# Shorter normalisation chain, reordered odd steps and a weight block with a place of its own, in a pair-mixing and expert layer on one Trainium2 core

## The chip, the core and the metric

The kernel runs on one core of a Trainium2 chip. The metric is the device time of one execution in microseconds (us). Three executions of the kernel before took 2839.78, 2846.76 and 2856.62 us; the median, 2846.76 us, is what the changed kernel is compared with.

## What is computed

The input x is 512 x 512 tokens of 128 channels, float32. Two residual layers follow each other. Cut to what matters:

```
xn = (x - mean(x)) / sqrt(var(x) + 1e-6)                # over the 128 channels
a  = sigmoid((xn@Wa1 + ba1) * (xn@Wa2 + ba2))           # 16 channels, b alike
g  = sigmoid(xn@Wg + bg)                                # 128 channels
z[i,j,c] = sum_k a[i,k,c] * b[k,j,c]
x  = x + g * (layernorm(z) @ Wz + bz)

t  = x as 262144 tokens;  tn = layernorm(t)
probs = softmax(tn @ gate_w.T + gate_b, over the tokens)  # for each of 64 experts
topv, topi = the 8 best tokens of each expert
pooled[e] = sum_k topv[k,e] * tn[topi[k,e]]
h = gelu([pooled, 1] @ weight1[e]);  o = [h, 1] @ weight2[e]   # 128 -> 512 -> 128
t[topi[k,e]] += topv[k,e] * o[e]
```

## The kernel before

Each engine has a program of its own, and they meet at semaphores. A group is 128 rows i by 8 columns j (1024 tokens, 512 KB); there are 256 groups. There are three parts.

**Pass one** (about 17 to 1050 us of the trace) goes through the 256 groups in chunks of 16; a chunk is one turn of a hardware loop on every engine but TensorE (PE), whose code is written out. VectorE (DVE) takes the statistics of the 8 token tiles of group n (`stats`, L875). After every second group, so in the even steps, it works out mean and root for a pair of groups with 16 columns in a chain of small dependent operations (`norm_op`, L834 to L848, called through `chain`). Each waits for the one before it by the semaphore chain1, whose values are counted from base = pair * CH1. Steps 0 to 12 stand in the even step, one between each two tiles' statistics; step 12 ends the root (L820). Step 13 (L848) multiplies mean and root and stands first in the odd step; it signals norm_ready. GpSimd (POOL) waits for norm_ready and normalises 7 of a group's 8 tiles in place (L524); DVE does the eighth (L919). PE transposes the normalised tiles (L1323) and projects them (L1326). ScalarE (ACT) copies and applies the sigmoid (L663, L667, L672). DVE multiplies two projections of group n - 7 (`product`, L870), ACT writes a and b (L688). ACT's copy L667 waits for the product of two groups before. SyncE (SP) loads x eight groups ahead and stores g.

**Pass two** (about 1143 to 2700 us) goes through the same 256 groups in loops of 8 steps, after 19 blocks of z have been made. In step n DVE multiplies the low half of g with the second projection (L1014, signals gated_low), does a few steps of the root chain in even steps or its last one in odd steps (L820, L825, L827), multiplies the high half (L1022), finds the 8 largest logits of group n - 4 (`V.max`, L1030), waits for y_low, takes the statistics of the first tile (L1035), finds the places of the 8 largest (`V.max_index`, L1045, signals cand_done), in odd steps scales the logits of group n - 3 (L1054, signals logit_ready), takes the other seven tiles' statistics with the root chain between them in even steps, and in even steps takes a block of z (L939). POOL adds the residual to the low half (L590, waits for gated_low, signals y_low) and to the high half (L592, signals y_ready). In steps with u % 4 = 1 POOL then does the sums of two blocks of z (L548, L551), in steps with u % 4 = 3 it normalises a batch of z (L568, L572). ACT's exponential (L752) waits for cand_done; PE's transposes of logits (L1399) wait for logit_ready and for the exponential before.

**The tail** (from about 2720 us): the candidates come back from HBM, the winners are found, 8 rows for each expert are gathered and pooled. The first part of `b_flat` holds weight1 of all experts (`w_sb`), loaded during the last eighth of pass two. PE multiplies with weight1 in eight parts of 8 experts (L1447) and signals h1_done after each; SP waits for h1_done c + 1 and loads weight2 of the same 8 experts over them (L493, four transfers of 512 KB to a part). PE multiplies with weight2 (L1476) in the same order, waiting for w2_in[c] ahead of each part. Ahead of all this, from 2722.8 us, SP issues the loads of the candidates and of the last rows of both weights (L481 to L484), and then waits for mine_ready and send_ready for two small copies.

Of the kernel before, what the change touches and what calls it, by code (L numbers as in the profile page):

```python
# [9 lines left out]
ALU = mybir.AluOpType  # L10
# [4 lines left out]
CZ = 128  # L15
C = 16
E = 64
HID = 512
K = 8
# [12 lines left out]
GT = 8  # L32
# [6 lines left out]
NX1 = 8  # L39
NX = 4  # L40

CH1 = 13
CH2 = 12
CH3 = 12

# [7 lines left out]
def build(nc, x, Wa1, ba1, Wa2, ba2, Wb1, bb1, Wb2, bb2, ln2_g, ln2_b, Wg, bg, Wz, bz,  # L53
# [32 lines left out]
    with ctx:  # L86
# [128 lines left out]
        iota16 = carve(2 * K)  # L215
        base_col = carve(1)
        parity = carve(1).bitcast(U32)


        w_sb = b_flat[:, 0:E * HID].rearrange("p (e h) -> p e h", h=HID)  # L220
# [169 lines left out]
        def _(sp):  # L390
# [91 lines left out]
            for half in range(2):  # L482
                sp.dma_start(w1_last[half * E:(half + 1) * E], weight1[:, CZ, :]).then_inc(last_in, 16)
                sp.dma_start(w2_last[half * E:(half + 1) * E], weight2[:, HID, :]).then_inc(last_in, 16)  # L484
            sp.wait_ge(mine_ready, 1)
            sp.dma_start(pair[0:E, 1], mine[E:2 * E]).then_inc(pair_in, 16)
            sp.wait_ge(send_ready, 1)
            sp.dma_start(got[E:2 * E], send[0:E, 1]).then_inc(got_in, 16)
            for c in range(EC):
                sp.wait_ge(h1_done, c + 1)  # L490
                for q in range(4):
                    e = expert(c * EH, q)
                    sp.dma_start(w_sb[:, e:e + EH].rearrange("p e (g o) -> p e g o", g=4),  # L493
                                 weight2[e:e + EH, 0:HID, :].rearrange("e (p g) o -> p e g o", g=4)
                                 ).then_inc(w2_in[c], 16)
        @block.gpsimd
        def _(pool):
# [17 lines left out]
            def body1(r):  # L515
                for u in range(U1):
                    n = r * U1 + u
                    if not valid(n):
                        continue
                    s, par, i = u % NX1, u // 2 % 2, u % 2 * GT  # L520
                    pool.wait_ge(norm_ready, r * (U1 // 2) + u // 2 + 1)
                    pool.sem_inc(pool_gate, 1)
                    for t in range(GT - 1):
                        norm = G.tensor_scalar(x_in[:, s, t], x_in[:, s, t], norm1[:, par, 0, i + t:i + t + 1],  # L524
                                               norm1[:, par, 1, i + t:i + t + 1], ALU.mult, ALU.add)
                        if t == HT - 1:
                            norm.then_inc(xn_low, 1)
                    norm.then_inc(xn_high, 1)
# [250 lines left out]
        def _(dve):  # L779
# [53 lines left out]
            def norm_op(i, par, base):  # L833

                st, y, mean = st1[:, par], norm1[:, par, 0], norm1[:, par, 1]
                if i > 1:
                    dve.wait_ge(chain1, base + i)
                    dve.sem_inc(dve_gate, 1)
                if i < 3:
                    spread_op(i, st, tmp1, EPS_C, 2).then_inc(chain1, 1)  # L840
                elif i == 3:
                    V.scalar_tensor_tensor(mean, tmp1[:, 0], 0.5, st[:, :, 4], ALU.mult, ALU.add).then_inc(chain1, 1)
                elif i == 4:
                    spread_op(3, st, tmp1, EPS_C, 2).then_inc(chain1, 1)
                elif i < 13:
                    root_op(i - 5, tmp1[:, 1], y, tmp1[:, 3], tmp1[:, 2]).then_inc(chain1, 1)
                else:
                    V.scalar_tensor_tensor(mean, mean, -1.0, y, ALU.mult, ALU.mult).then_inc(norm_ready, 1)  # L848

            def body1(r):  # L850
                for u in range(U1):
                    n = r * U1 + u
                    even = u % 2 == 0
                    cu = u - 2 if even else u - 3
                    b = r * (U1 // 2) + cu // 2
                    chains = valid(b, NPAIR)
                    par = cu // 2 % 2
                    base = b * CH1

                    def chain(*ops):  # L860
                        if chains:
                            for i in ops:
                                norm_op(i, par, base)

                    def product(m, v):
                        if valid(m):
                            dve.wait_ge(p1_ready, 2 * m + 2)
                            since(dve, ab_ready, m)
                            dve.sem_inc(dve_gate, 1)
                            V.tensor_tensor(prod.rearrange("p w t -> p t w"), proj[:, v % 2, :, 2 * C:4 * C],  # L870
                                            proj[:, v % 2, :, 0:2 * C], ALU.mult).then_inc(prod_ready, 1)

                    def stats(t):
                        if valid(n):
                            last = V.bn_stats(st1[:, u // 2 % 2, u % 2 * GT + t], x_in[:, u % NX1, t])  # L875
                            if t == GT - 1:
                                last.then_inc(bn_done, 1)

                    if chains and even:
                        dve.wait_ge(bn_done, 2 * b + 2)  # L880
                        since(dve, xn_high, 2 * b - 2)
                        since(dve, xn_own, 2 * b - 2)
                        dve.sem_inc(dve_gate, 1)
                        chain(0, 1)
                    else:
                        chain(13)
                    if valid(n):
                        dve.wait_ge(x_loaded[u % NX1], (r * (U1 // NX1) + u // NX1 + 1) * 16)
                    stats(0)
                    if even:  # L890
                        chain(2, 3)
                    stats(1)
                    if even:
                        chain(4)
                    stats(2)
                    if even:
                        chain(5)
                    stats(3)
                    if even:
                        chain(6)  # L900
                    product(n - 7, u - 7)
                    if even:
                        chain(7)
                    stats(4)
                    if even:
                        chain(8)
                    stats(5)
                    if even:
                        chain(9)
                    stats(6)  # L910
                    if even:
                        chain(10)
                    stats(7)
                    if even:
                        chain(11)
                    m, v = n - 3, u - 3
                    if valid(m):
                        dve.wait_ge(norm_ready, (r * (U1 // 2) + v // 2) + 1)
                        V.tensor_scalar(x_in[:, v % NX1, GT - 1], x_in[:, v % NX1, GT - 1],  # L919
                                        norm1[:, v // 2 % 2, 0, v % 2 * GT + GT - 1:v % 2 * GT + GT],  # L920
                                        norm1[:, v // 2 % 2, 1, v % 2 * GT + GT - 1:v % 2 * GT + GT],
                                        ALU.mult, ALU.add).then_inc(xn_own, 1)
                    if even:
                        chain(12)

# [57 lines left out]
            def body2(r, h, rr):  # L983
                for u in range(U2):
# [51 lines left out]
                            if t == GT - 1:  # L1036
                                last.then_inc(ybn_done, 1)

                    if bn:
                        dve.wait_ge(y_low, n + 1)  # L1040
                    stats(0)
                    if valid(m):
                        dve.wait_ge(max_done, m + 1)
                        dve.sem_inc(dve_gate, 1)
                        V.max_index(out=place[:, b, s], in_max=cand[:, b, s, 0:K], in_values=psum[:, 6, :]).then_inc(cand_done, 1)  # L1045
                    k, w = n - 3, (u - 3) % U2
                    if u % 2 == 1 and valid(k):
                        dve.wait_ge(l_psum, k + 1)
# [4 lines left out]
                        root = yroot[:, w // 2 % 2, w % 2 * GT:(w % 2 + 1) * GT]  # L1053
                        V.tensor_tensor(logit, psum[:, 4 + w % 2, :].rearrange("p (t e) -> p t e", e=E),  # L1054
                                        root.unsqueeze(2).to_broadcast([P, GT, E]), ALU.mult).then_inc(logit_ready, 1)
                    if u == 2:
                        finish(0)
                    if u == 3:
# [233 lines left out]
        def _(pe):  # L1292
# [176 lines left out]
            for ii in range(16):  # L1469
                if ii % EH == 0:  # L1470
                    pe.wait_ge(w2_in[ii // EH], 64)
                for g in range(4):
                    for q in range(4):
                        e = expert(ii, q)
                        j, i = e // 32, e % 32
                        last = PE.matmul(psum[32 * q:32 * (q + 1), 4, 0:CZ], hidden4[:, g, j, 32 * i:32 * (i + 1)],  # L1476
                                         w_sb[:, e, g * CZ:(g + 1) * CZ], start=(ii == 0 and g == 0),
                                         stop=(ii == 15 and g == 3))
            last.then_inc(o_psum, 1)
            pe.wait_ge(ot_ready, 1)  # L1480
# [32 lines left out]
```

## Time and profile before

| | us |
|---|---|
| median of three runs | 2846.76 |
| the profiled execution | 2845.97 |
| its span, first to last instruction | 2844.3 |
| busy: PE / DVE / POOL / ACT | 2492.0 / 2419.6 / 1833.7 / 1600.7 |

The span lies 1.7 us under the time of its own execution, and that execution 0.8 us under the median. Busy times say how much of the span an engine had work; PE's is modelled and counts a waiting pipeline as work. Three of the views below are lists in order of time: an instruction's start, its duration, engine, line, tile written and tiles read, and in brackets the idle time of the engine ahead of it with what ended it. DVE starts an instruction before the one ahead has ended if the two are independent, so costs are read from start to start.

### The profile page before, as it was taken

How to read it: one execution, taken by the hardware profiler on the slowest of the kernel's cores; microseconds unless marked ns; L12 is line 12 of the kernel's file. 1: busy time of each engine (PE TensorE's matmuls, PEld its weight loads, DVE VectorE, ACT ScalarE, POOL GpSimd, SP SyncE). 2: the span in 40 equal slices, each digit the busy share in tenths (PEclk: the TensorE clock that was granted, in tenths of full speed). 3: DMA queues.
4: the chain of work that ended last, by engine and by line, in shares of the span. 5: the costliest groups of instructions: out<-in, count | busy, mean ns of one | idle time of the engine just before them, and what ended most of it. 6: DMA issues, size and time to landing. Idle time of an engine off the chain costs nothing. (4 is left out here: it accounts for less than half of the span.)

```text
span 2844.3 us, 74908 instructions
## 1 busy us (share of the span) xinstructions
PE 2492.0 (88%) x16595; PEld 2052.9 (72%) x16595; DVE 2419.6 (85%) x9699; ACT 1600.7 (56%) x4096; POOL 1833.7 (64%) x2714
## 2 busy tenths in 40 slices
PE   6999999999999985999999889999899999988816
PEld 5888888888888874677777667777676777766614
DVE  7999999999989971899999899998898899998941
ACT  4877777877777771454554445544444445444410
POOL 5988888888878863665665566655655656554520
PEclk9999999999999998999999999999999999999958
DMA  6888888888888864788887878878878878889916
GB/s 204 279 281 277 275 279 274 273 273 275 280 280 272 282 226 136 269 296 273 290 289 270 277 270 290 291 267 278 269 274 284 276 271 288 280 323 338 334 32 241
DMA packets 276026, 763.60 MB, mean 268 GB/s; under 512 B 45234, under 2 KB 78452, under 8 KB 275572
## 3 DMA queue, kind: packets, MB, share of 16 engines
q1 hardware_dynamic: 246988, 740.20, 77.1%
q10 hardware_dynamic: 28200, 19.35, 2.3%
q8 instruction: 104, 1.70, 0.2%
q14 instruction: 222, 1.82, 0.2%
q0 software_dynamic: 512, 0.53, 0.1%
HBM read 472.00 MB, written 287.97 MB: 267 GB/s over the span
## 5 line engine op out<-in xcount | busy, mean ns | idle before, releaser
L524 POOL TENSOR_SCALAR arena<-arena 128x128 f32<-128x128 f32 x1792 | 855.4, 492 | 194.2 <-DVE arena L848 194.2
L1326 PE MATMUL psum<-w_all,arena 128*128 128x192 f32 x4096 | 921.8, 330 | 0.1
L590 POOL TENSOR_TENSOR arena<-arena 128x512 f32<-128x512 f32 x256 | 326.1, 1274 | 571.0 <-DVE arena L1014 381.4
L1326 PEld LDWEIGHTS psum<-w_all,arena 128*128 128x128 f32 x4096 | 636.8, 196 | 40.8 <-ACT arena L672 0.3
L1323 PE MATMUL psum<-ident,arena 128*128 128x128 f32 x2048 | 573.0, 280 | 67.9 <-ACT arena L672 41.7
L1035 DVE BATCH_NORM_STATS2 arena<-arena 128x6 f32<-128x128 f32 x2048 | 518.3, 283 | 67.7 <-POOL arena L590 65.2
L743 ACT ACTIVATE arena<-psum 128x1024 f32<-128x1024 f32 x256 | 267.0, 1043 | 441.7 <-PE psum L1407 432.3
L875 DVE BATCH_NORM_STATS2 arena<-arena 128x6 f32<-128x128 f32 x2048 | 508.0, 279 | 5.7 <-issue 3.8
L1407 PE MATMUL psum<-w_exp,arena 128*128 128x64 f32 x4096 | 494.1, 275 | 0.0
L1407 PEld LDWEIGHTS psum<-w_exp,arena 128*128 128x128 f32 x4096 | 487.1, 195 | 0.0
L1368 PE MATMUL psum<-arena 64*128 64x512 f32 x1024 | 304.7, 673 | 113.7 <-DVE arena L1022 111.5
L663 ACT ACTIVATE arena<-psum 128x512 f32<-128x512 f32 x512 | 306.6, 599 | 137.7 <-PE psum L1326 129.2
L1323 PEld LDWEIGHTS psum<-ident,arena 128*128 128x128 f32 x2048 | 290.9, 142 | 123.4 <-issue 79.9
L1392 PEld LDWEIGHTS psum<-ident,arena 128*128 128x128 f32 x2048 | 241.2, 146 | 129.2 <-POOL arena L590 39.5
L592 POOL TENSOR_TENSOR arena<-arena 128x512 f32<-128x512 f32 x256 | 324.4, 1267 | 0.0
L1392 PE MATMUL psum<-ident,arena 128*128 128x128 f32 x2048 | 297.7, 286 | 29.7 <-ACT arena L743 14.2
L672 ACT ACTIVATE arena<-psum 128x512 f32<-128x512 f32 x512 | 308.2, 602 | 10.2 <-PE psum L1323 10.2
L1355 PEld LDWEIGHTS psum<-b_flat,arena 128*128 128x128 f32 x1024 | 196.0, 201 | 148.6 <-issue 110.3
L1355 PE MATMUL psum<-b_flat,arena 128*128 (+1 forms) x1024 | 270.5, 411 | 32.4 <-DMA arena<-aT_dram 28.9
L752 ACT ACTIVATE psum<-psum,arena 128x512 f32<-128x512 f32 x256 | 169.5, 662 | 187.2 <-DVE arena L1045 177.1
L736 ACT ACTIVATE arena<-psum,arena 128x64 f32<-128x64 f32 x1024 | 223.7, 329 | 66.8 <-issue 25.3
L667 ACT ACTIVATE arena<-psum 128x256 f32<-128x256 f32 x512 | 197.0, 385 | 75.0 <-DVE arena L870 68.4
(187 smaller groups left out, 3239.3 us busy)
## 6 DMA issues: line engine op xcount, KB each, us to landing
arena<-in_x_dram SPq DMA_DIRECT2D x512, 512.0 KB, 5.1
gate_dram<-arena SPq DMA_DIRECT2D x256, 512.0 KB, 5.8
arena<-gate_dram SPq DMA_DIRECT2D x256, 512.0 KB, 5.7
out_dram<-arena SPq DMA_DIRECT2D x256, 512.0 KB, 3.2
arena<-aT_dram SPq DMA_DIRECT2D x128, 256.0 KB, 5.3
aT_dram<-arena SPq DMA_DIRECT2D x64, 256.0 KB, 2.8
b_flat<-in_L_ffn_weight_dram ACTq DMA_DIRECT2D x64, 256.0 KB, 5.6
b_flat<-in_L_ffn_weight_dram SPq DMA_DIRECT2D x32, 512.0 KB, 11.5
```

The source lines that it names most:

```text
L524: norm = G.tensor_scalar(x_in[:, s, t], x_in[:, s, t], norm1[:, par, 0, i + t:i + t + 1], norm1[:, par, 1, i + t:i + t + 1], ALU.mult, ALU ...
L590: G.tensor_tensor(yg[:, s, 0:HT], yg[:, s, 0:HT], xg[:, s, 0:HT], ALU.add).then_inc(y_low, 1)
L592: G.tensor_tensor(yg[:, s, HT:GT], yg[:, s, HT:GT], xg[:, s, HT:GT], ALU.add).then_inc(y_ready, 1)
L663: A.activation(g_out[:, v % 4, half * HT:(half + 1) * HT].rearrange("p (b t) c -> p b t c", b=2), banks[:, :, :, 4 * C:], ACT.Sigmoid).the ...
L672: A.activation(xT1[:, half], psum[:, half, :], ACT.Copy, bias=1.0).then_inc(xt_ready, 1)
L875: last = V.bn_stats(st1[:, u // 2 % 2, u % 2 * GT + t], x_in[:, u % NX1, t])
L1035: last = V.bn_stats(st2[:, u // 2 % 2, u % 2 * GT + t], yg[:, u % NX, t])
L1323: xt = PE.transpose(psum[:, half, t * P:(t + 1) * P], x_in[:, u % NX1, half * HT + t], ident[:, :])
L1326: pr = PE.matmul(psum[:, 2 + 2 * half + t // 2, at:at + 4 * C + CZ], xT1[:, half, t * P:(t + 1) * P], w_all[:, :], start=True, stop=True)
L1355: last = PE.matmul(psum[:, bank, 0:SLAB], at_in[:, slot, k], ba_all[:, k, c, z_cols(slab)], start=(k == 0), stop=(k == KB - 1))
L1392: last = PE.transpose(psum[:, 2 + t // HT, t % HT * P:(t % HT + 1) * P], yg[:, v % NX, t], ident[:, :])
L1407: last = PE.matmul(psum[:, 4 + v % 2, t * E:(t + 1) * E], yT[:, t * P:(t + 1) * P], w_exp[:, :], start=True, stop=True)
```

## The change

Pass one: the mean is kept with its sign turned (step 3), step 13 of the chain goes, step 12 signals norm_ready itself, and all normalisations add first and multiply then. Pass two: in odd steps the order of DVE's work after `V.max` is logits, index search, wait for y_low and first tile, where it was wait and first tile, index search, logits; even steps stay as they are. Tail: weight2 of the first 8 experts gets a place of its own, 4096 columns in the arena, and is loaded right behind the last rows of the weights, ahead of the wait for mine_ready; the loop of loads starts with part 1.

```diff
-CH1 = 13
+CH1 = 12
+        w2_first = carve(4, EH, HID)
...
+            for q in range(4):
+                e = expert(0, q)
+                sp.dma_start(w2_first[:, q].rearrange("p e (g o) -> p e g o", g=4),
+                             weight2[e:e + EH, 0:HID, :].rearrange("e (p g) o -> p e g o", g=4)
+                             ).then_inc(w2_in[0], 16)
             sp.wait_ge(mine_ready, 1)
...
-            for c in range(EC):
+            for c in range(1, EC):
                 sp.wait_ge(h1_done, c + 1)
...
-                        norm = G.tensor_scalar(x_in[:, s, t], x_in[:, s, t], norm1[:, par, 0, i + t:i + t + 1],
-                                               norm1[:, par, 1, i + t:i + t + 1], ALU.mult, ALU.add)
+                        norm = G.tensor_scalar(x_in[:, s, t], x_in[:, s, t], norm1[:, par, 1, i + t:i + t + 1],
+                                               norm1[:, par, 0, i + t:i + t + 1], ALU.add, ALU.mult)
...
                 elif i == 3:
-                    V.scalar_tensor_tensor(mean, tmp1[:, 0], 0.5, st[:, :, 4], ALU.mult, ALU.add).then_inc(chain1, 1)
+                    V.scalar_tensor_tensor(mean, tmp1[:, 0], -0.5, st[:, :, 4], ALU.mult, ALU.subtract).then_inc(chain1, 1)
                 elif i == 4:
                     spread_op(3, st, tmp1, EPS_C, 2).then_inc(chain1, 1)
-                elif i < 13:
-                    root_op(i - 5, tmp1[:, 1], y, tmp1[:, 3], tmp1[:, 2]).then_inc(chain1, 1)
                 else:
-                    V.scalar_tensor_tensor(mean, mean, -1.0, y, ALU.mult, ALU.mult).then_inc(norm_ready, 1)
+                    root_op(i - 5, tmp1[:, 1], y, tmp1[:, 3], tmp1[:, 2]).then_inc(chain1 if i < 12 else norm_ready, 1)
...
-                    else:
-                        chain(13)
...
-                    if bn:
+                    if bn and u % 2 == 0:
                         dve.wait_ge(y_low, n + 1)
-                    stats(0)
-                    if valid(m):
-                        dve.wait_ge(max_done, m + 1)
-                        dve.sem_inc(dve_gate, 1)
-                        V.max_index(out=place[:, b, s], in_max=cand[:, b, s, 0:K], in_values=psum[:, 6, :]).then_inc(cand_done, 1)
+                    if u % 2 == 0:
+                        stats(0)
                     k, w = n - 3, (u - 3) % U2
                     if u % 2 == 1 and valid(k):
...
                         V.tensor_tensor(logit, psum[:, 4 + w % 2, :].rearrange("p (t e) -> p t e", e=E),
                                         root.unsqueeze(2).to_broadcast([P, GT, E]), ALU.mult).then_inc(logit_ready, 1)
+                    if valid(m):
+                        dve.wait_ge(max_done, m + 1)
+                        dve.sem_inc(dve_gate, 1)
+                        V.max_index(out=place[:, b, s], in_max=cand[:, b, s, 0:K], in_values=psum[:, 6, :]).then_inc(cand_done, 1)
+                    if bn and u % 2 == 1:
+                        dve.wait_ge(y_low, n + 1)
+                    if u % 2 == 1:
+                        stats(0)
...
-                                         w_sb[:, e, g * CZ:(g + 1) * CZ], start=(ii == 0 and g == 0),
+                                         (w2_first[:, q, ii] if ii < EH else w_sb[:, e])[:, g * CZ:(g + 1) * CZ],
+                                         start=(ii == 0 and g == 0),
```

The eighth tile on DVE (L919) is changed in the same way as POOL's.

## Rows read from the trace of the kernel before

**Rows 1.** The head of the page.

```profile
span 2844.3 us, 74908 instructions
```

**Rows 2.** Pass one, one chunk: busy us (and instructions) of PE, PEld, DVE, ACT, POOL; clock, DMA share, GB/s.

```profile
597.00:662.00 65.00, 61.28 (x401) 55.23 (x399) 58.52 (x271) 50.90 (x116) 52.94 (x112) 0.97 0.85 274
```

**Rows 3.** The waits between 200 and 1000 us, of DVE, PE and ACT: us in total, times, longest.

```profile
DVE arena L825 <- issue: 14.3, 6, 2.6
DVE arena L825 <- POOL arena L524: 11.5, 6, 2.1
...
PE psum L1323 <- ACT arena L672: 38.8, 30, 2.9
...
ACT arena L667 <- DVE arena L870: 61.2, 110, 3.0
```

**Rows 4.** DVE in order of time at the end of a chain in pass one.

```profile
616.94 0.16 DVE L820 SCALAR_TENSOR_TENSOR arena<-arena 128x16 f32<-128x16 f32 x1
617.24 0.18 DVE L848 SCALAR_TENSOR_TENSOR arena<-arena 128x16 f32<-128x16 f32 x1
617.34 0.86 DVE L875 BATCH_NORM_STATS2 arena<-arena 128x6 f32<-128x128 f32 x4
```

**Rows 5.** Groups by line, 200 to 1000 us: busy us, mean ns, idle before with releaser.

```profile
L848 DVE SCALAR_TENSOR_TENSOR arena<-arena 128x16 f32<-128x16 f32 x99 | 17.3, 175 | 17.6 <-DVE arena L820 5.0
```

**Rows 6.** POOL in order of time, the 14 normalisations of the same pair.

```profile
617.63 6.71 POOL L524 TENSOR_SCALAR arena<-arena 128x128 f32<-128x128 f32 x14 [0.89 <-DVE arena L848]
```

**Rows 7.** DVE in order of time, an odd and an even step of pass two.

```profile
1815.71 0.69 DVE L1030 MAX8 arena<-psum 128x8 f32<-128x512 f32 x1
1816.59 0.29 DVE L1035 BATCH_NORM_STATS2 arena<-arena 128x6 f32<-128x128 f32 x1 [0.19 <-POOL arena L590]
...
1816.86 0.69 DVE L1045 FIND_INDEX8 arena<-arena,psum 128x8 uint32<-128x512 f32 x1
1817.47 0.67 DVE L1054 TENSOR_TENSOR arena<-psum,arena 128x512 f32<-128x512 f32 x1
...
1821.02 0.68 DVE L1030 MAX8 arena<-psum 128x8 f32<-128x512 f32 x1
1821.66 0.29 DVE L1035 BATCH_NORM_STATS2 arena<-arena 128x6 f32<-128x128 f32 x1
```

**Rows 8.** POOL in order of time over the same two steps.

```profile
1815.29 1.27 POOL L590 TENSOR_TENSOR arena<-arena 128x512 f32<-128x512 f32 x1 [4.01 <-DVE arena L1014]
...
1817.73 1.30 POOL L568 TENSOR_TENSOR arena<-b_flat,arena 128x512 f32 x1
1819.30 1.06 POOL L572 TENSOR_TENSOR arena<-arena 128x512 f32<-128x512 f32 x1 [0.27 <-POOL arena L568]
1820.31 1.31 POOL L590 TENSOR_TENSOR arena<-arena 128x512 f32<-128x512 f32 x1
```

**Rows 9.** The waits over the whole span that bear on pass two.

```profile
POOL arena L590 <- DVE arena L1014: 381.4, 98, 6.8
...
POOL arena L590 <- issue: 189.3, 55, 5.5
...
DVE arena L1035 <- POOL arena L590: 65.2, 180, 1.1
```

**Rows 10.** The tail in order of time: PE's weight loads, SP's loads, PE's second layer.

```profile
2779.43 0.20 PEld L1447 LDWEIGHTS psum<-b_flat,arena 128*32 128x32 f32 x4 [0.66 <-issue]
2779.72 36.94 SPq L493 DMA_DIRECT2D b_flat<-in_L_ffn_weight_dram  x32
...
2781.34 0.12 PEld L1447 LDWEIGHTS psum<-b_flat,arena 128*32 128x32 f32 x4 [0.31 <-issue]
...
2806.41 8.95 PE L1476 MATMUL psum<-b_flat 128*32 128x128 f32 x247
...
2823.51 5.67 PE L1476 MATMUL psum<-b_flat 128*32 128x128 f32 x137 [2.79 <-issue]
```

**Rows 11.** GB/s of the DMA engines from 2720 to 2845 us, in 40 slices.

```profile
GB/s 11 271 211 0 0 0 0 0 1 0 1 0 1 42 42 3 0 0 5 120 402 389 387 387 388 386 388 386 386 387 386 386 389 222 5 0 0 21 42 21
```

More of the change, by code:

```diff
@@ L919, in body1 @@
                         V.tensor_scalar(x_in[:, v % NX1, GT - 1], x_in[:, v % NX1, GT - 1],
+                                        norm1[:, v // 2 % 2, 1, v % 2 * GT + GT - 1:v % 2 * GT + GT],
                                         norm1[:, v // 2 % 2, 0, v % 2 * GT + GT - 1:v % 2 * GT + GT],
-                                        norm1[:, v // 2 % 2, 1, v % 2 * GT + GT - 1:v % 2 * GT + GT],
-                                        ALU.mult, ALU.add).then_inc(xn_own, 1)
+                                        ALU.add, ALU.mult).then_inc(xn_own, 1)
                     if even:
```

## The prediction

> **What bounds the kernel now.** I read the page first, for the span of 2844.3 us [rows 1] and for where the three parts lie; then the stretches, then who waits for whom in each pass, and last the instructions in order of time, because the edits are all shorter than a microsecond and have to be priced from start to start.
>
> In pass one a chunk of 16 groups takes about 65 us. DVE is busy for 58.5 us of it and PE for 61.3 [rows 2]. PE looks like the bound. The waits say otherwise: in 800 us DVE waits at the head of a chain 12 times, once to a chunk, 25.8 us together, while PE waits 38.8 us for ACT's copies, and ACT's copies 61.2 us for DVE's products [rows 3]. So DVE is a stream of short instructions that hardly ever waits, and the others follow it. The reader is to see in the waits that the engine with the smaller busy share leads.
>
> In pass two a pair of steps goes round a loop through two engines. In the odd step DVE's L1014 releases POOL, which adds both halves, then has work on z, then adds the low half of the even step; only then may DVE go on with the even step's first tile. In the pair shown POOL starts at 1815.29, is occupied until 1821.62, and DVE takes that tile at 1821.66 [rows 7, 8]. In the tail the loads of weight2 set the end: from about 2781 us on they run at 386 GB/s until 2824.9 [rows 11], and PE, which began at 2806.41, has its last stretch only from 2823.51 on [rows 10].
>
> **Pass one, step 13 goes.** The last step of the root starts at 616.94, step 13 at 617.24 and the next tile's statistics at 617.34 [rows 4]. From the root to the statistics that is 0.40 us. Without step 13 two independent instructions stand next to each other, and such a distance is 0.10 us, as between step 13 and the statistics now. That saves 0.30 us; most of it is the wait for the result of the root, not the 175 ns of work. It happens once to a pair, 128 times: 38.4 us. Step 13 lies behind an idle time of its own for 17.6 us in 99 cases [rows 5]; 5.0 us of that are 13 longer waits of 0.38, and if those go too, the saving is 128 x (5.0 / 99) = 6.5 us less what is left of a normal gap, so at most some 5 us more. The far ends are 43 us and, if only the work of step 13 counts, 128 x 0.175 = 22.4 us. I take 38.4, from the distance in time, since the row shows an engine that does nothing else meanwhile.
>
> The Trainium skill ("VectorE: DVE Perf Modes", the section on the DRAIN you can't avoid) says that a semaphore between two VectorE operations costs nothing beyond the flush that each has anyway. By that the wait ahead of step 13 would be free, and the saving would be near the lower end. The rows speak against it here: 0.30 us from start to start where the first operation takes 0.16 [rows 4].
>
> Who could fail to follow? POOL's 14 normalisations take 6.71 us after 0.89 us of idleness [rows 6]; norm_ready comes earlier by as much as the pair gets shorter, so POOL keeps some 0.6 us of idleness per pair. PE has 65 - 61.3 = 3.7 us idle in a chunk and is asked to give up 8 x 0.30 = 2.4. That fits, but only if PE also gives up a part of its stop once per chunk, about 38.8 / 12.3 = 3.2 us [rows 2, 3]. I think that it does: it stops because it has run up to the limit set by DVE's products, and a faster DVE moves this limit away. DMA would go from 274 to about 285 GB/s; 386 is moved in the tail [rows 2, 11], and DVE doesn't wait for x. The swapped order of add and multiply and the sign of the mean I cost at nothing: same instructions, same operands.
>
> **Pass two, the odd steps.** DVE waits 180 times for POOL's low half, 65.2 us [rows 9]. In the odd steps it is 0.19 us [rows 7]: the first tile could start some 0.64 after L1030 as in the even step (1821.02 to 1821.66), but starts 0.88 after. The new order puts 0.60 us of logits and 0.67 of index search before that wait, by which time POOL is done. DVE gets 0.2 us shorter in each odd step, 128 x 0.2 = 25.6 us if nothing else held. But POOL's way from the odd L1014 to the even low half isn't touched by this: L568 and L572 are busy until 1820.36 and L590 starts at 1820.31 (the ends overlap by 0.05) [rows 8]. DVE would come to the even tile at about 1821.45 and wait until 1821.62. The wait moves from the odd step to the even one. It is a gain only where POOL was idle ahead of the even L590: POOL's L590 waited 98 + 55 = 153 times [rows 9], 128 of those are odd steps, so 25 even ones. 25 x 0.2 = 5 us. The ends are 25.6 us gained, and a loss of up to 13: index search ends 1.84 us behind L1030's start now (1817.55 - 1815.71 [rows 7]) and would end 0.60 + 0.60 + 0.75 = 1.95 behind it, with the logits ahead of it; ACT's exponential comes as much later, and behind that PE's transposes of logits, 128 x 0.1. I take the 5 us gained, as POOL's rows show no idleness to put a gain into.
>
> **Tail, the first eighth of weight2.** Removed from the loads that set the end: an eighth of 16.8 MB, 2.1 MB at 386 GB/s [rows 11], 5.4 us. But the loop now starts with the second part's h1_done. The first came with the weights of 2779.43, just ahead of SP's 2779.72, the second with those of 2781.34 [rows 10], so 1.9 us later. Net 3.5 us. PE has to keep up: from 2806.41 on it does 247 records in 8.95 us, so 512 in 18.5, to 2824.9; the end of its last stretch was 2829.2 and would be 2825.7. That holds by 0.8 us. The four added issues cost SP some 4 us (36.94 / 32 = 1.15 each [rows 10]) at a place where it only waits for mine_ready, far from due; behind them on SP's queue stand the two small copies, which are issued after that wait. The 5.4 us of transfers fall in slices that move nothing, apart from the end of the candidates' load [rows 11], for which I allow up to 1 us. 3.5 us gained, between 2 and 5.
>
> **Sum.** 38.4 + 5 + 3.5 = 46.9 us off the profiled execution's 2845.97 gives 2799.1; the median lies 0.8 us above that execution, which I leave out. About 2799 us.
>
> **The rivals.**
> - *PE takes over in pass one.* If its stop once per chunk stays at 3.2 us, it can give up only 3.7 - 3.2 = 0.5 to about 1.2 us per chunk (its busy time is modelled), so 8 to 19 us over 16 chunks. With 8.5 us of the rest that is 2819 to 2830. For it: PE is busy for 61.3 of 65 us. Against: what it waits for is DVE. Chance 0.14.
> - *Only the work of step 13 is saved:* the idle time ahead of it stays, since the sequencer of DVE needs it anyway between two instructions there. 22.4 + 8.5 off, 2815 us. Against: step 13 and the statistics are 0.10 apart [rows 4]. Chance 0.06. (It is also what the rule on the DRAIN in the Trainium skill's page "VectorE: DVE Perf Modes" comes to.)
> - *Pass two gains its full 25.6 us,* because POOL's work on z moves up too, or an even wait was slack of another kind: 2846 - 38.4 - 25.6 - 3.5 = 2778.5. Against: POOL is busy without a gap there. Chance 0.12.
> - *DVE's saving in pass one becomes a wait for something I haven't seen* (a load of x, a copy of ACT), so that pass one stays as it is: 2837.5. This is also the case that the change doesn't do what it says. Chance 0.05.
> - *Slower: POOL's normalisation in the new order.* POOL does 7 of 8 tiles, at 6.71 / 14 = 0.48 us each [rows 6], and no row shows add before multiply. A pair has about 7.8 us; POOL becomes the bound above (7.5 - 0.3) / 14 = 0.51 us. At 0.56 a pair takes 14 x 0.56 + 0.3 = 8.1 us and, with 2.2 us for the stop in each chunk [rows 3], a chunk 67.3 instead of 65: 37 us more, less 8.5 elsewhere, 2874 us. It decides for slower from about 0.55 on. Against: both orders are two operations on the same 128 columns. Chance 0.04.
>
> **How the numbers follow.** My case has the remaining 0.59, with 2785 to 2812 as its own range (terms: 22 to 43 is narrowed to 33 to 43 in it, pass two 0 to 13, tail 2 to 5). To hold 8 in 10 the range takes in the single-work case and most of PE's, and the upper part of the full gain in pass two: 2780 to 2826. A measurement of this kernel can tell about 0.5% (14 us) from no change. Faster by more than that are all but the last two rivals: 0.91; within it 0.05; slower 0.04.
>
> **What would show it.** In the changed profile: (1) the statistics start 0.1 us after the last root step, and a chunk takes about 62.6 us, with PE's wait for ACT shrunk from 3.2 us per chunk; (2) POOL's 14 normalisations still take 6.7 us; (3) in pass two no wait for POOL in odd steps, and in even steps more by nearly the same sum, the pair of steps still about 12.1 us; (4) four loads at about 2726 us before, and the loads' end 3.5 us nearer to the start of the first layer. Wrong it would be if PE shows waits no longer but a chunk still takes 64 us or more, if a pair in pass two gets shorter by 0.2 us, or if POOL's normalisation changes its duration.

## The result, and the profile after

The changed kernel takes 2830.13 us (median of 7 runs, 2824.65 to 2833.86) against 2848.48 for the kernel before (7 runs beside it): a ratio of 0.994, 95% interval 0.9925 to 0.9955, some 17 us less. It is faster by just over the 0.5% that can be told, and 31 us slower than forecast, outside the range. The profiled executions differ by 15.9 us in their spans [rows 1].

```profile
span 2828.4 us, 74540 instructions
```

I cut the span at four instructions: step 3 of the chain marks pass one from its first to its last pair, and the first multiplication of a step marks pass two. These rows (instructions of one line; duration in ns min/median/max; first and last start in us) are the kernel before and then the changed one:

```profile
L842 DVE SCALAR_TENSOR_TENSOR arena<-arena x128: 185/191/300, 19.7 to 1041.2; 128x16 f32<-128x16 f32 x128
L1014 DVE TENSOR_TENSOR arena<-psum,arena x256: 668/683/693, 1143.3 to 2697.4; 128x512 f32<-128x512 f32 x128
```
```profile
L848 DVE SCALAR_TENSOR_TENSOR arena<-arena x128: 185/294/301, 19.7 to 1040.5; 128x16 f32<-128x16 f32 x128
L1016 DVE TENSOR_TENSOR arena<-psum,arena x256: 667/684/694, 1140.6 to 2683.3; 128x512 f32<-128x512 f32 x128
```

Pass one went from 1021.5 to 1020.8 us, where I had 38 less. Pass two went from 1554.1 to 1542.7: 11.4 less, where I had 5. What lies between them got 2 us shorter, and the tail 1.8. So the miss is in pass one. One chunk of it (columns as in [rows 2]):

```profile
597.00:662.00 65.00, 60.66 (x407) 54.72 (x406) 58.50 (x270) 51.58 (x118) 54.33 (x115) 1.00 0.86 278
```

and the waits from 200 to 1000 us, the counterpart of [rows 3]:

```profile
DVE arena L874 <- issue: 35.7, 78, 1.1
DVE arena L831 <- issue: 29.0, 12, 3.6
DVE arena L874 <- ACT b_flat L694: 9.5, 14, 1.9
...
PE psum L1330 <- ACT arena L678: 51.8, 48, 3.6
```

DVE now waits 45.2 us ahead of its product (L874), 92 times at 198 products, where it had waited 7.3 us, 13 times, and PE's waits for ACT grew from 38.8 to 51.8 us. The stop at the head of the chain once per chunk is still there (29.0 us). In order of time, DVE and ACT after a chain, the counterpart of [rows 4]:

```profile
640.82 0.17 DVE L826 SCALAR_TENSOR_TENSOR arena<-arena 128x16 f32<-128x16 f32 x1
...
640.90 0.86 DVE L879 BATCH_NORM_STATS2 arena<-arena 128x6 f32<-128x128 f32 x4
...
641.50 0.46 ACT L694 ACTIVATE b_flat<-arena 128x256 f32 x1
...
642.09 0.64 DVE L874 TENSOR_TENSOR arena<-arena 128x256 f32<-128x256 f32 x1 [0.33 <-issue]
642.77 0.38 ACT L673 ACTIVATE arena<-psum 128x256 f32<-128x256 f32 x1
```

The price was right: from the root's last step to the statistics there are now 0.08 us where there were 0.40, 0.32 less. But 0.33 us of waiting stand a microsecond later. ACT's sigmoid of the product before (L694) ends at 641.96, and only then may DVE overwrite the single product buffer, at 642.09. It ends at 642.73, and at 642.77 ACT starts the copy L673, which needs just this product. Between the sigmoid of one group and this copy ACT's program has one instruction of 0.6 us (L669). DVE's product fits into that place and no other: early, DVE waits; late, ACT waits, and PE behind it. The engines move in lockstep, once per group. "issue" as a releaser means that the profile shows nothing; here the instruction that ended 0.13 us before tells.

The turn of the loop shows the other side (DVE, ACT, PE):

```profile
653.85 0.19 DVE L831 TENSOR_TENSOR arena<-arena 128x16 f32<-128x16 f32 x1 [2.14 <-issue]
...
656.26 0.62 DVE L874 TENSOR_TENSOR arena<-arena 128x256 f32<-128x256 f32 x1
...
656.92 0.38 ACT L673 ACTIVATE arena<-psum 128x256 f32<-128x256 f32 x1 [2.29 <-DVE arena L874]
...
657.89 0.30 PE L1330 MATMUL psum<-ident,arena 128*128 128x128 f32 x1 [2.26 <-ACT arena L678]
```

DVE stops for 2.14 us, ACT for 2.29 and PE for 2.26: the stop is handed on whole.

### The profile page after: what moved, and what is told of

Its sections match the earlier page's. It is cut to its first block and busy times, and to the rows that moved or that the text cites. A ratio compares the mean times of both kernels' runs of the same rounds, so it can differ in the third digit from the quotient of the medians.

```text
span 2828.4 us, 74540 instructions
## 1 busy us (share of the span) xinstructions
PE 2473.5 (87%) x16595; PEld 2047.8 (72%) x16595; DVE 2410.2 (85%) x9571; ACT 1595.3 (56%) x4096; POOL 1830.8 (65%) x2714
## 5 line engine op out<-in xcount | busy, mean ns | idle before, releaser
L1037 DVE BATCH_NORM_STATS2 arena<-arena 128x6 f32<-128x128 f32 x2048 | 504.9, 282 | 45.0 <-POOL arena L596 42.7
L879 DVE BATCH_NORM_STATS2 arena<-arena 128x6 f32<-128x128 f32 x2048 | 506.6, 278 | 0.4 <-issue 0.3
L669 ACT ACTIVATE arena<-psum 128x512 f32<-128x512 f32 x512 | 306.6, 599 | 140.0 <-PE psum L1333 128.6
L1375 PE MATMUL psum<-arena 64*128 64x512 f32 x1024 | 299.0, 661 | 95.6 <-DVE arena L1024 91.2
L673 ACT ACTIVATE arena<-psum 128x256 f32<-128x256 f32 x512 | 196.9, 385 | 75.0 <-DVE arena L874 73.1
## 6 DMA issues: line engine op xcount, KB each, us to landing
b_flat<-in_L_ffn_weight_dram SPq DMA_DIRECT2D x28, 512.0 KB, 11.4
```

The costliest lines, as they stand in the source:

```text
L669: A.activation(g_out[:, v % 4, half * HT:(half + 1) * HT].rearrange("p (b t) c -> p b t c", b=2), banks[:, :, :, 4 * C:], ACT.Sigmoid).the ...
L1037: last = V.bn_stats(st2[:, u // 2 % 2, u % 2 * GT + t], yg[:, u % NX, t])
```

## The experiments

"Late" and "early" below are the places of ACT's sigmoid L694, "looped" and "written out" the form of pass one.

**The three parts alone.** Each of these is the kernel before with one part of the diff above.

Chain only:

> The kernel before with the chain edit alone (step 13 gone, add before multiply). My prediction has 38 us less. The changed kernel's trace has a chunk of pass one at 65.0 us as before, with 45 us of new waits of DVE ahead of its product in 800 us. Theory A (the engines of pass one move in lockstep, because the product buffer is single and ScalarE writes a and b at the end of its step): no gain, within 5 us of the kernel before. Rival B (chain gain is real and something in the other two edits takes it back): 30 us or more faster.

2841.77 us, ratio 0.9994 (0.998 to 1.0008): no gain that can be told. Pass one by its first and last step 3 is 1018.1 us, 3.4 less than before. One profile's pass one is good to some 2 us: five profiles with step 13, the loop and the late sigmoid have 1019.5 to 1023.8, four without step 13 have 1016.1 to 1020.8. Theory A holds, rival B falls.

Order only:

> The kernel before with the order of the odd steps of pass two alone. Prediction: 5 us faster. The changed kernel's trace has pass two 11.4 us shorter (1554.2 to 1542.7 between its first and last L1014/L1016). If that belongs to the order: 8 to 15 us faster. If the traces only differ by chance there: 0 to 5.

2836.6 us, ratio 0.9978 (0.9965 to 0.9991), 6 us. Pass two is 1544.6 us, 9.5 less in this one profile; where the gain lies is taken up below.

Loads only:

> The kernel before with weight2's first eighth in its own place alone. Prediction 3.5 us faster. In the changed kernel's trace PE's last stretch starts 2.1 us after the last weights have landed, where before it started 1.4 us before that, so the loads don't set the end there: 1 to 2 us faster, which the times can hardly show; the trace from the last L1014 to the end 142.5 to 143.5 instead of 144.4.

2845.37 us, ratio 0.999 (0.9977 to 1.0003): nothing that can be told. From the start of the last L1014 to the end of the span it takes 144.4 us, but the chain-only and order-only kernels, whose loads are the old ones, have 144.4 and 145.0 too. So the 146.9 of the kernel before is scatter, and the 1.8 us of the changed kernel can't be put down to the loads.

By their ratios the three parts come to some 11 us, the whole change to 17. Each ratio is good to about 4 us either way, so whether something is missing can't be told.

**Lockstep taken away.** ACT's sigmoid moves from the end of its step to behind the first half's copies; the product's buffer is free some 2.5 us earlier:

```diff
                             A.activation(xT1[:, half], psum[:, half, :], ACT.Copy, bias=1.0).then_inc(xt_ready, 1)
+                        m, v = n - 3, (u - 3) % U1
+                        if half == 0 and valid(m):
+                            act.wait_ge(prod_ready, m + 1)
...
+                            A.activation(ba_all[...], prod..., ACT.Sigmoid).then_inc(ab_ready, 1)
```

> The changed kernel, with ScalarE's sigmoid of the product (a and b) moved from the end of its step to behind the first half's copies. Nothing is left out; ScalarE does the same work. Theory A (lockstep through the single product buffer: DVE may write the product of a group only in the 0.6 us between ScalarE's sigmoid of the one before and its copy of the one after next): DVE may now run ahead by some 2.5 us, its waits ahead of the product go, the 2 us stop of DVE at each turn of the loop is partly absorbed, and a chunk falls from 65.0 to 62 to 63 us: 30 to 45 us faster than the changed kernel, about 2790 to 2800. Theory C (PE has no time to give: 61 of 65 us busy plus a stop that stays): a chunk stays above 64 us, 2815 to 2832.

2783.81 us, ratio 0.979 (0.9768 to 0.9812): 46 us under the changed kernel. Pass one takes 972.4 us. DVE's chains start at even distances, and POOL follows each:

```profile
605.46 0.20 DVE L831 TENSOR_TENSOR arena<-arena 128x16 f32<-128x16 f32 x1
...
612.77 0.20 DVE L831 TENSOR_TENSOR arena<-arena 128x16 f32<-128x16 f32 x1
...
623.67 0.19 DVE L831 TENSOR_TENSOR arena<-arena 128x16 f32<-128x16 f32 x1 [3.50 <-issue]
```

A regular pair takes 7.31 us, the pair with the turn 10.90. The control is the same move on the kernel before:

> The kernel before (chain with step 13, old order, old loads) with ScalarE's sigmoid of the product moved behind the first half's copies, and nothing else. The changed kernel with this move took 2784 us, 46 less than without. Theory A (lockstep): DVE, with its 0.3 us more per pair, is then the bound: a regular pair of pass one takes 7.31 + 0.3 = 7.6 to 7.75 us, a chunk 63.5 to 65, the whole 2815 to 2845; the chain edit is worth 25 to 45 us here, where without the move it was worth 2. Rival D (the move alone is the gain, the chain has nothing to do with it): 2790 to 2805 us.

2817.79 us, ratio 0.9909 (0.9892 to 0.9925). Pass one takes 999.2 us, 26.8 more than with the change: the chain edit is worth 27 us here, and 3 without the move. It isn't 38, as the turn takes some back: an ordinary pair falls from 7.7 to 7.3 us, but the pair with the turn and the one after it take 17.7 us together where they took 17.2. The move by itself is worth 22 us of pass one, so rival D has a part of the truth, but not the whole.

**The turns taken away.** `phase1` without `Fori`:

```diff
-            body(0)
-            body(1)
-            with eng.Fori(2, NCHUNK) as r:
-                body(r)
-            body(NCHUNK)
-            body(NCHUNK + 1)
+            for r in range(NCHUNK + 2):
+                body(r)
```

First on DVE only, early sigmoid:

> The changed kernel with the early sigmoid (2784 us) and DVE's program of pass one written out for all chunks, so that DVE has no loop there; the other engines keep theirs. If DVE's stop of 3.5 us at each turn is its own loop's jump: the stop goes, 14 x 2 to 3.5 us, 2735 to 2760. If another engine's turn causes it (ACT, SP or POOL): no change, the stop stays as a wait.

2757.62 us, ratio 0.9688 (0.9672 to 0.9704), pass one 942.0 us, 30 less: the stop is DVE's own. What in the jump takes the time isn't shown. Then on DVE, ACT, POOL and SP:

> The changed kernel with the early sigmoid and pass one written out on DVE, ACT, POOL and SP. No stops at the turns: chunks of 58.5 to 59.5 us instead of 61.85 (eight pairs at 7.3 to 7.4), 2735 to 2755. If written-out code has stops of its own: more.

2744.6 us, ratio 0.9636 (0.9617 to 0.9655), pass one 930.3 us. And the same with the late sigmoid:

> The changed kernel with pass one written out, without the early sigmoid. Theory A says that lockstep costs something without the turns too, since PE's steps are uneven (3.5 us, and 3.85 where it turns a): chunks of 60.5 to 61.5 as in the first two, which are written out already (60.0 and 61.2): 2775 to 2790. If lockstep hurts only through the turn's stop: chunks of 59 as with the early sigmoid.

2777.23 us, ratio 0.9756 (0.974 to 0.9773), pass one 964.9 us. Two controls are the kernel before, written out, first with the early and then with the late sigmoid:

> The kernel before (step 13 in the chain, old order, old loads) with the early sigmoid and pass one written out on all engines. With the change on top this was 2744.6 us, chunks of 58.65 us with PE busy all the time. My prediction's price (0.30 us per pair, 38 us) holds if DVE is the bound here: pairs of 7.6 us, chunks of 60.5 to 61, pass one 33 to 38 us longer than with the change, the whole 2785 to 2795. If PE is the bound here too: chunks below 59.5, 2760 or less.

2766.13 us, ratio 0.9734 (0.9708 to 0.9759), pass one 952.6 us; I had expected 2785 at least.

> The kernel before with pass one written out and nothing else. With the change on top this was 2777.2 us, chunks of 60.85. Lockstep without turns of the loop: chunks of 61.5 to 62.5, so the chain edit is worth 10 to 25 us in pass one here, between its 3 us with loops and its worth with the early sigmoid.

2788.47 us, ratio 0.9805 (0.9785 to 0.9824), pass one 968.7 us; 3.8 more than with the change, not 10 to 25. Together, the length of pass one in us ("gone" in the last three rows is the whole change, of which only the chain edit touches pass one):

| | step 13 there | step 13 gone | its worth |
|---|---|---|---|
| looped, late | 1021.5 | 1018.1 (chain alone) | 3.4 |
| looped, early | 999.2 | 972.4 | 26.8 |
| written out, late | 968.7 | 964.9 | 3.8 |
| written out, early | 952.6 | 930.3 | 22.3 |

The late sigmoid alone decides whether step 13 is worth something; the turns cost much, but take nothing from it. In the last row it is worth less than 38, most likely since PE has become the bound. One stretch of each, first without and then with step 13 (columns as in [rows 2]):

```profile
597.00:662.00 65.00, 64.92 (x446) 60.06 (x446) 62.64 (x293) 55.44 (x130) 60.99 (x126) 1.00 0.92 304
```
```profile
597.00:662.00 65.00, 64.41 (x438) 59.17 (x437) 61.73 (x295) 54.48 (x126) 58.60 (x121) 1.00 0.90 303
```

Without step 13 PE is busy for 64.92 of 65 us at a granted clock of 1.00, and from 200 to 900 us it waits 1.1 us in all; a chunk takes 58.65 us. With step 13 a chunk took 60.15 and PE waited 7.1 us in the same stretch, so it had little left to give, where 8 x 0.30 us per chunk were on offer. PE's busy time is modelled, so that PE is the bound is argued and not shown.

**Pass two, who takes the gain back.** POOL's two sums cut to 16 of 256 columns (the variance of z is wrong), with the old and the new order:

```diff
-                    G.tensor_tensor(z_sum, z_sum, z[:, par, c, :], ALU.add).then_inc(z_summed, 1)
+                    G.tensor_tensor(z_sum[:, 0:16], z_sum[:, 0:16], z[:, par, c, 0:16], ALU.add).then_inc(z_summed, 1)
...
-                    G.tensor_tensor(z_var, z_var, z_sq[:, slot], ALU.add).then_inc(z_summed, 1)
+                    G.tensor_tensor(z_var[:, 0:16], z_var[:, 0:16], z_sq[:, slot, 0:16], ALU.add).then_inc(z_summed, 1)
```

> The kernel before with the sums of z and of its square on GpSimd in pass two cut to 16 of 256 columns (the variance is wrong). Base of the next kernel. In steps with u % 4 = 1 GpSimd is then free long before the even step's low half: steps u % 4 = 1 and 2 together, 12.10 us in the kernel before, fall by about the 0.56 us that DVE waits there. Pairs with u % 4 = 3 and 0 stay at 12.50.

> The same with the order of the odd steps changed. If POOL's work on z is what takes the order's gain back (my step in the prediction), the pair u % 4 = 1 and 2 is now shorter than in the kernel without sums and with the old order by the full 0.2 to 0.25 us, while with all sums the order made it 12.05 from 12.10; the pair 3 and 0, whose work on POOL is untouched, gains 0.1 as before. Rival: the pair 1 and 2 gains 0.05 to 0.1 as before, and something else takes the gain back.

The two took 2817.02 and 2798.05 us (one run each). From the starts of L1014, median of the pairs of steps up to step 224, in us. A slab is 32 steps, and the three pairs around its last steps (u % 4 = 1, 3 and 1) are counted apart, as a mean:

| steps u % 4 | old order | new | old, short sums | new, short sums |
|---|---|---|---|---|
| 1 and 2 (42 pairs) | 12.08 | 12.08 | 11.48 | 11.19 |
| 3 and 0 (49 pairs) | 11.57 | 11.58 | 11.57 | 11.58 |
| around a slab's end (21 pairs) | 13.33 | 13.02 | 13.04 | 12.74 |

With all sums the order gives nothing in an ordinary pair. With short sums it gives 0.29 us in steps 1 and 2, where the sums stood, and still nothing in 3 and 0, where POOL has its other work on z. With all sums its gain lies around the ends of the slabs, 21 x 0.30 = 6.4 us of the 9.5; in one pair there POOL has only two copies instead of four sums and was idle ahead of the even step's L590 (kernel before):

```profile
1513.62 0.39 POOL L553 COPY arena<-b_flat 128x256 f32<-128x256 f32 x1
1516.15 1.27 POOL L590 TENSOR_TENSOR arena<-arena 128x512 f32<-128x512 f32 x1 [0.27 <-issue]
```

The rest of the 9.5 is in the first steps (0.7) and in steps that scatter from run to run: pass two takes 1546.6 to 1555.9 us in six profiles with the old order and all sums, and 1539.0 to 1552.9 in eight with the new one and a loop.

DVE's waits for POOL from 1300 to 2500 us, in the kernel before and the order-only kernel, then with short sums in the old and the new order:

```profile
DVE arena L1035 <- POOL arena L590: 53.1, 144, 1.1
```
```profile
DVE arena L1035 <- POOL arena L590: 35.5, 47, 1.2
```
```profile
DVE arena L1035 <- POOL arena L590: 26.4, 106, 1.2
```
```profile
DVE arena L1035 <- POOL arena L590: 8.0, 7, 1.1
```

The 47 waits that the new order leaves are those of the even steps, 0.76 us each, and with short sums 40 of them are gone. But they were 46 waits of 0.76 us in the kernel before too: they didn't grow. An odd step went from 5.00 to 4.71 us, and the 0.29 us came back in the even step at another place, L825, a small operation right behind L1014. Kernel before, then order-only, 1300 to 2500 us:

```profile
L825 DVE TENSOR_TENSOR arena<-arena x97: 172/223/814, 1307.8 to 2489.8; 128x16 f32<-128x16 f32 x97
```
```profile
L825 DVE TENSOR_TENSOR arena<-arena x98: 171/514/819, 1304.6 to 2492.7; 128x16 f32<-128x16 f32 x98
```

In steps u % 4 = 2 it now lasts 0.51 us (median) instead of 0.22, and it ends within 0.05 us of the end of POOL's operation on z that runs beside it, in both kernels; in steps 0 it is 0.68 instead of 0.38. With short sums it lasts 0.18 in steps 2, in either order. So DVE loses inside L825 what it gained in the odd step. In steps 2 it then still waits for POOL's low half, so POOL's way sets the end, as predicted; in steps 0 it doesn't, and whether L825 or POOL's way sets the end there isn't shown.

**The tail: what the end waits for.** PE's second layer in the changed kernel, the counterpart of [rows 10], and the added loads:

```profile
2710.64 2.21 SPq L488 DMA_DIRECT2D arena<-in_L_ffn_weight_dram  x4
...
2791.64 3.19 PE L1483 MATMUL psum<-arena,b_flat 128*32 128x128 f32 x64
2794.66 5.19 PE L1483 MATMUL psum<-b_flat 128*32 128x128 f32 x183
2801.46 3.70 PE L1483 MATMUL psum<-b_flat 128*32 128x128 f32 x128 [1.61 <-issue]
2807.67 5.67 PE L1483 MATMUL psum<-b_flat 128*32 128x128 f32 x137 [2.52 <-issue]
```

PE stops after 64 + 183 = 247 records and after 375, in the kernel before too (247 in [rows 10], and its last stretch has the same 137). A part of the weights is 64 records, so neither is a border of a part. First without the 28 loads:

```diff
-                for q in range(4):
-                    e = expert(c * EH, q)
-                    sp.dma_start(w_sb[:, e:e + EH]...).then_inc(w2_in[c], 16)
+                sp.sem_inc(w2_in[c], 64)
```

> The changed kernel without the 28 loads of parts 1 to 7 of weight2 (SP only raises the semaphores; PE multiplies with weight1's values in their place, so the expert rows are wrong). The two stops of PE in the second layer, 1.61 us after 247 records and 2.52 us after 375, stand at the same records in all traces, not at the borders of the parts (64 records). If they are the arrival of weights: both stops go and the 512 records take 15 us or less. If they are the supply of PE's instructions: both stay where they are, at 1 to 3 us; if they get clearly shorter, the loads slowed that supply.

```profile
2800.38 3.46 PE L1479 MATMUL psum<-arena,b_flat 128*32 128x128 f32 x64
2803.66 12.40 PE L1479 MATMUL psum<-b_flat 128*32 128x128 f32 x448
```

No stop, 15.7 us for all (one profiled run, 2832.88 us as a whole; its pass two came out 10 us longer than the changed kernel's, which hides the tail's gain in the total). Then with all loads, but PE multiplies with the first part alone and awaits no other (SP does the waiting, behind its last load):

```diff
-                if ii % EH == 0:
+                if ii == 0:
                     pe.wait_ge(w2_in[ii // EH], 64)
...
-                                         (w2_first[:, q, ii] if ii < EH else w_sb[:, e])[:, g * CZ:(g + 1) * CZ],
+                                         w2_first[:, q, ii % EH, g * CZ:(g + 1) * CZ],
```

> The changed kernel with all its loads of weight2, but PE multiplies every part with the first eighth (in its own place) and waits for that alone; the loads of parts 1 to 7 run as before and nobody reads them (the expert rows are wrong). Without the loads PE's two stops in the second layer were gone. Theory E (PE's instructions come late while the loads use the DMA engines): the stops stay, 1.6 and 2.5 us, after 247 and 375 records. Rival F (PE waits for weights): they go, and the 512 records take 15 to 16 us as without the loads.

```profile
2785.65 8.90 PE L1485 MATMUL psum<-arena,b_flat 128*32 128x128 f32 x247
2796.24 3.70 PE L1485 MATMUL psum<-arena,b_flat 128*32 128x128 f32 x128 [1.70 <-issue]
2802.46 5.67 PE L1485 MATMUL psum<-arena,b_flat 128*32 128x128 f32 x137 [2.52 <-issue]
```

The run takes 2824.91 us. The stops stay, at the same records and of nearly the same length, and rival F falls: PE doesn't wait for weights there. What it lacks is most likely its next instructions, which come late while the loads keep the DMA engines busy. In the changed kernel the queue of instructions shows one fetch from 2799.03 to 2800.09 us and one from 2805.23 to 2806.28, and PE goes on 1.37 and 1.39 us after their ends; without weights to wait for it is 1.42 and 1.44. The queue between 2798 and 2800 us:

```profile
q8 instruction: 1, 0.02, 3.3%
```

**Both passes written out,** early sigmoid, the whole change on top:

> The changed kernel with the early sigmoid and both passes written out on all engines. Pass two has 21 turns of its loop. If each stops the engines by 1.5 to 3 us as in pass one: 30 to 60 us less than 2744.6, 2685 to 2715. If pass two's turns are hidden, since its engines have waits to give up: 2735 to 2745.

2681.0 us, ratio 0.9419 (0.9397 to 0.9442). Pass two falls from 1546.8 to 1481.7 us, 65 less. Not all of it is turns: the pairs of steps 7 and 0, the only ones with a turn in them, give 26 us, and the others give 37. An ordinary pair of steps 1 and 2, without a turn, falls from 12.09 to 11.63 us. What makes the looped body itself slower isn't shown. This is the fastest version here, 149 us under the changed kernel.

## Why the prediction was wrong

**Pass one: the step that failed** is the paragraph on who could fail to follow. The price of step 13, 0.30 us per pair, was right (0.32 measured), and so was that DVE led in the kernel before. Wrong was that PE "has run up to the limit set by DVE's products, and a faster DVE moves this limit away". The limit has two sides. DVE's product also has to stay behind ACT's sigmoid of the group before, because there is one product buffer and ACT takes the sigmoid at the end of its step. DVE ran up against that side at once: 45 us of waits before the product, none of which I had looked for, since there were only 7 us of them in the trace of before. The single buffer and the place of L694 in ACT's program were in the code. I weighed each engine's idle time, 3.7 us of a chunk for PE, and not the distance by which two neighbours may drift apart. The rival with a chance of 0.05, a wait for "a copy of ACT" with 2837.5 us, has the mechanism, though the instruction waited for was ACT's sigmoid. By its number the rival that PE takes over, 2819 to 2830, came nearer still, and that would have been luck: PE's stop at the turn stayed, but as DVE's stop handed on. PE is likely the bound only after the lockstep and the turns are gone.

The rule that I set against the rows, from the Trainium skill ("VectorE: DVE Perf Modes", section The DRAIN you can't avoid), that a semaphore between two VectorE operations costs nothing beyond the flush, did not hold in this place: 0.40 us from root to statistics became 0.08 when an operation of 175 ns and its wait went.

**Pass two: right in its bound and near in its size, wrong in where the time comes back.** POOL's work on z allows the even step no earlier start; the short sums show it, as the whole 0.29 us stays in steps 1 and 2 once the sums are short. I had a gain in 25 even steps at 0.2 us; the traces have it in 21 pairs around the ends of the slabs at 0.30, and the order-only kernel gains 6 us where I had 5. That 25 and 21 lie so near is partly luck, as I counted waits and didn't look where they were. "The wait moves from the odd step to the even one" failed in its detail: the waits ahead of the even tile stayed at 0.76 us, the sum of all waits for POOL fell from 53.1 to 35.5 us, and what grew is the time inside L825.

**Tail: the step that failed** is "the loads of weight2 set the end". 5.4 us of transfers less and 1.9 us of later start should have given 3.5; the loads-only kernel gives nothing that can be told. In both kernels the last stretch starts behind a stop that stays when PE awaits no weights, most likely a late supply of instructions. My check that PE keeps up, to 0.8 us, was made with its records alone and left out the idle time between its stretches, which I had read as waiting for weights.

**Slower through POOL's new order of operations** didn't happen: POOL's 1792 normalisations have a mean of 490 ns, against 492.

## What to carry to other kernels

Before a leading engine's saved time is booked as a gain, list for each buffer between it and its neighbours the earliest and the latest moment of its use; an idle share of some per cent says nothing if the two moments are half a microsecond apart. A wait that hardly exists in the trace of before can appear in full, so look in the code for what stands right behind the limit. And count records in a stretch: a stop that falls on no border of the program's own parts is hardly a wait of the program; take the waits away, as here, to be sure.

## What was not expected of the hardware

The stop at the turn of a loop on DVE is 2.14 us in the changed kernel and 3.50 with the early sigmoid (both rows above), and written out it is gone. DVE's L825, 128x16 with two inputs, doesn't end before the operation that POOL has under way beside it, which made it 0.51 us long instead of 0.22. PE's code of the second layer, unrolled, stops for 1.6 and 2.5 us, 128 matmuls apart, while 386 GB/s of loads run, and not at all without them; 128 matmuls before the first stop it goes through without one. The Trainium skill ("Advanced Engine Details and Errata", section ISA Cache) has blocks of 16 KB, 256 instructions; that agrees with the trace, where 128 matmuls and their 128 weight loads lie between the two stops and a fetch is 16384 bytes.
